# Two layer norms and the input's rounding moved from VectorE to ScalarE in an eight-tile decoder block, with a new order of the convolution's hops and of the closing part

## The chip, the cores and the metric

One core of one Trainium2 chip runs the whole program. The time is device microseconds of that core; lower is better. Engines are named as in the profile: PE (TensorE), DVE (VectorE), ACT (ScalarE), POOL (GpSimd) and SP (SyncE, which issues the DMAs here).

## What is computed

The input x has 8 sequences of 256 tokens and 512 features. One decoder block of three parts is applied, each followed by a layer norm over the residual sum:

```python
x = _layernorm(x + mixer(x))        # rmsnorm, ternary in-projection with 8-bit activations, 4-tap convolution,
                                    # dt/B/C projections, gated recurrence, silu, 8-bit out-projection
x = _layernorm(x + wkv(k=x, v=ctx)) # running weighted average over the tokens
x = _layernorm(x + ffn(x))          # ternary W1, gelu, ternary W2, 4-bit rounding with one scale for all of y
def _layernorm(x, eps=1e-05):
    m = jnp.mean(x, -1, keepdims=True); v = jnp.var(x, -1, keepdims=True)
    return (x - m) / jnp.sqrt(v + eps)
```

The 8-bit roundings are per token: scale by 127 over the token's largest absolute value, round, clip. The scale of the last 4-bit rounding is the maximum over the whole output, so the last norm can't start before the last sequence's feed-forward part has ended.

## The kernel before

A tile b is one sequence (two halves of 128 tokens on the partitions, or 512 or 1024 channels in blocks of 128). Every engine has a list of steps written out by hand: a `prologue`, a `body(b)` for b = 1 to 5, and a `drain`; `at(step, b)` skips what lies outside 0 to 7. One `body(b)` handles three tiles at different depths: the projections and convolution of b+2, the recurrence of b+1, the mixer's end of b, and the wkv end and the feed-forward of b-1. Engines meet through counting semaphores alone, so a step that waits holds up all that stands behind it in its own engine's list.

The path through the parts that matter here (lines of before):

- **The input of tile b+2.** POOL multiplies x by the norm weight into `xw` (`x_scaled`, L474) and computes the rms factor (L477, L479). DVE takes the row maximum (`x_maximum`, L1050) and in `x_quantised` works out the scale `sr` in four operations of 128x2 (L1056 to L1062), then scales and rounds by adding a large constant (L1065, two of 128x512) and subtracts it again into bf16 `xi` (L1068). PE transposes `xi` (L1545), ACT copies the result (`x_transposed`, L639), PE projects (L1527 with `w_in`), DVE evicts (`projected`, L1075).
- **The convolution.** ACT makes two taps of each of 8 channel blocks (`conv_tap`, L652 and L653), DVE the other two and the sum (`conv`, L1082 to L1089). Then come what is called the hops here: PE transposes to tokens (`conv_tokens`, L1568), DVE takes the maximum and scale (`conv_scales`, L1096 to L1100), ACT rounds (`conv_rounded`, L658), PE transposes back (`conv_channels`, L1578), ACT subtracts the constant (L664); each of these is done for the two halves of the tokens, in one PSUM area `two` that many steps share. PE spreads the row scales (L1534), ACT copies them (`row_scales`, L672, L673), and the next projections (`products`, L1527 with `w_dt` and `w_x`) are evicted and clamped by DVE (`product_out`, L1116, L1122).
- **The mixer's end.** PE transposes y (L1611), DVE finds its scale (`y_scales`, L1193 to L1198), ACT rounds (`y_rounded`, L721), PE transposes back (L1623), ACT copies (L728), PE multiplies (`mixer_out`, L1634), DVE adds the residual into `xr` and takes mean and variance (L1215, L1203, L1206). POOL makes 1/sqrt(variance + eps) (`rsqrt`, L490, L492). DVE applies the norm (`mixer_norm`, L1225, two of 128x512).
- **wkv.** PE transposes (`keys`, L1641), ACT takes the exponential (L735), DVE multiplies by the values and runs the sums (`values`, `wkv_below`, `wkv_above`), ACT inverts the denominator (`denominator`, L741, L743), DVE finishes (`average`, L1158), PE transposes back (`average_back`, L1659), DVE adds and takes statistics (`mixed`, L1255, L1203, L1206), POOL again L490 and L492, DVE applies the norm (`mixed_norm`, L1261, two of 128x512).
- **Feed-forward.** PE transposes (`x2_transposed`, L1641), ACT makes the high half in fp16 (`x2_high`, L750), DVE the low half (`x2_low`, L1268). Then come eight pieces q. Of each, PE makes 256 hidden channels (`hidden`, L1677), ACT applies gelu, a scale and a rounding to fp16 (`gelu`, L761, L769, L771), POOL makes the low half (`hidden_low`, L485), and PE multiplies by W2 two pieces later (`output`, L1689). `ffn(b, q)` on PE is `hidden(b, q)` and then `output(b, q-2)`; `hidden(b, q)` waits for the gelu of piece q-1, and the scaling L769 of piece q for `output(b, q-2)`. DVE evicts (`ffn_out`, L1275, L1278).
- **The closing part.** After the last maximum (L1464 to L1469), ACT rounds the stored y of each tile (`last_rounded`, L933, L935), DVE adds and takes statistics (`last_sum`, L1475 to L1481), POOL makes the factor (L559, L561), DVE and ACT each normalise one half (`last_norm`, L1486 and L1487, L940), and SP stores.

PE's list in the middle of a body, as written out (L1769 to L1785):

```python
at(mixer_out, b);  at(ffn, b - 1, 1);  at(ffn, b - 1, 2);  at(keys, b)
at(ffn, b - 1, 3); at(ffn, b - 1, 4);  at(conv_tokens, b + 2, 0)
at(ffn, b - 1, 5); at(conv_tokens, b + 2, 1); at(ffn, b - 1, 6); at(conv_channels, b + 2, 0)
at(ffn, b - 1, 7); at(conv_channels, b + 2, 1); at(conv_rows, b + 2)
at(products, b + 2, DT_OUT, 0); at(ffn_last, b - 1); at(products, b + 2, DT_OUT, 1)
```

Of the kernel before, what the change touches and what calls it, by code (L numbers as in the profile page):

```python
# [32 lines left out]
P = 128  # L33
# [55 lines left out]
def build(nc, x, ctxt, win, wdt, wx, wout, w1, w2, pack, rows, out, x2_dram, y_dram):  # L89
    with ExitStack() as ctx:  # L90
# [106 lines left out]
        sm = sb("sm", [P, 64])  # L197
# [8 lines left out]
        ym = sm[:, 56:58]  # L206

# [46 lines left out]
        v1_done, rs1_done, x1_done = sig("v1_done"), sig("rs1_done"), sig("x1_done", 2)  # L254
# [10 lines left out]
        v2_done, rs2_done, x2_done = sig("v2_done"), sig("rs2_done"), sig("x2_done", 2)  # L265
# [181 lines left out]
        def _(pool):  # L447
# [39 lines left out]
            def rsqrt(b, ready, mv, rs, mid, done, eps):  # L487

                wait_apart(pool, pool_held, ready, b)
                g.tensor_scalar(rs, mv[:, :, 1], 1.0, eps, ALU.mult, ALU.add).then_inc(mid.sem, 1)  # L490
                wait(pool, mid, b)
                g.tensor_tensor(rs, rs, cst[:, 2:4], ALU.pow).then_inc(done.sem, 1)  # L492

            def mixer_rsqrt(b):
                rsqrt(b, ag1_done, mv1, rs1, v1_done, rs1_done, EPS / 4)

            def mixed_rsqrt(b):
                rsqrt(b, ag2_done, mv2, rs2, v2_done, rs2_done, EPS)
# [23 lines left out]
            def drain():  # L522
# [17 lines left out]
                hidden_low(6, 5)  # L540
                mixed_rsqrt(7)
                hidden_low(6, 6)
# [21 lines left out]
        def _(act):  # L564
# [70 lines left out]
            def x_transposed(b):  # L635
# [6 lines left out]
                s.activation(area["r1"], two[:, D:D + T], ACT.Identity, scale=ws["in"]).then_inc(r1_done.sem, 1)  # L642

# [129 lines left out]
            def prologue():  # L773
# [5 lines left out]
                weight("dt", range(count["dt"]))  # L779
                x_transposed(0)  # L780
# [15 lines left out]
                alpha(0, 1)  # L796
                x_transposed(1)
# [19 lines left out]
                y_rounded(0, 0)  # L817
                y_rounded(0, 1)
# [7 lines left out]
                conv_tap(2, 1)  # L826
                keys(0)
# [9 lines left out]
            def body(b):  # L837
# [22 lines left out]
                at(gelu, b - 1, 3)  # L860
                at(gelu, b - 1, 4)
                at(conv_rounded, b + 2, 0)
                at(gelu, b - 1, 5)
                at(conv_rounded, b + 2, 1)
                at(gelu, b - 1, 6)
                at(conv_channels, b + 2, 0)
                at(gelu, b - 1, 7)
                at(conv_channels, b + 2, 1)
# [5 lines left out]
            def drain():  # L874
# [3 lines left out]
                softplus_log(7, 1)  # L878
                alpha(7, 0)
# [10 lines left out]
                gelu(5, 1)  # L890
                gelu(5, 2)
# [991 lines left out]
```

## Time and profile before

| what | value |
|---|---|
| median of 3 runs | 1024.28 us (1024.25 to 1025.35) |
| the profiled execution | 1020.72 us, its span 1018.8 us |
| busy, share of the span | DVE 800.3 us (79%), ACT 676.8 us (66%), PE 627.3 us (62%), POOL 150.1 us (15%) |
| granted TensorE clock, mean | 0.831 of full speed |

The program has four stretches: about 336 us in which the weights are made ternary and tiles 0 to 2 are begun, five bodies of some 92 us, the drain up to 979 us and the closing part of 40 us. In a row of the timeline the first number is the start in us from the span's start and the second the duration; of a group that is merged the count stands behind it, and in brackets the idle time just before it with the instruction that ended it.

### The profile page before, as it was taken

How to read it: one execution, taken by the hardware profiler on the slowest of the kernel's cores; microseconds unless marked ns; L12 is line 12 of the kernel's file. 1: busy time of each engine (PE TensorE's matmuls, PEld its weight loads, DVE VectorE, ACT ScalarE, POOL GpSimd, SP SyncE). 2: the span in 40 equal slices, each digit the busy share in tenths (PEclk: the TensorE clock that was granted, in tenths of full speed). 3: DMA queues.
4: the chain of work that ended last, by engine and by line, in shares of the span. 5: the costliest groups of instructions: out<-in, count | busy, mean ns of one | idle time of the engine just before them, and what ended most of it. 6: DMA issues, size and time to landing. Idle time of an engine off the chain costs nothing.

```text
span 1018.8 us, 12446 instructions
## 1 busy us (share of the span) xinstructions
PE 627.3 (62%) x4290; PEld 468.8 (46%) x4298; DVE 800.3 (79%) x1274; ACT 676.8 (66%) x938; POOL 150.1 (15%) x151
## 2 busy tenths in 40 slices
PE   0304343161743958977896788778778976786920
PEld 0203232141632845665575567556655763454600
DVE  0834888987888789989999999999999999463137
ACT  7785837348442658767785877678587865666636
POOL 1100100000000102210311221031112104122214
PEclk9956676556875879989997999899899988888965
DMA  9600424000100020011002000200200020150004
GB/s 355 286 0 1 165 104 165 1 0 3 60 1 0 2 82 1 1 68 36 1 2 104 1 1 0 103 0 1 83 0 0 1 83 1 45 224 1 2 0 165
DMA packets 16142, 54.63 MB, mean 54 GB/s; under 512 B 1504, under 2 KB 1504, under 8 KB 13024
## 3 DMA queue, kind: packets, MB, share of 16 engines
q1 hardware_dynamic: 16096, 54.04, 14.1%
q8 instruction: 26, 0.43, 0.2%
q14 instruction: 20, 0.16, 0.1%
HBM read 44.08 MB, written 9.96 MB: 53 GB/s over the span
## 4 chain that ended last, share of the span: by engine, by line
DVE 36%; PE 25%; issue 19%; ACT 17%; POOL 2%; DMA 1%; DVEq 0%; POOLq 0%; ACTq 0%; SPq 0%
PE bigs L1527 8%; PE pair L1689 6%; PE hid L1677 5%; ACT work L589 3%; DVE work L1174 3%; DVE work L1116 3%; DVE work L1168 3%; DVE work L1181 2%; DVE sm L1193 2%; DVE sm L1096 2%; PE two L1641 1%; DVE work L1004 1%; PE two L1611 1%; DVE work L1143 1%; ACT work L652 1%
## 5 line engine op out<-in xcount | busy, mean ns | idle before, releaser
L1677 PE MATMUL hid<-work,w_late 128*128 128x256 f16 x1024 | 135.4, 291 | 25.7 <-ACT work L761 25.7
L1677 PEld LDWEIGHTS hid<-work,w_late 128*128 128x128 f16 x1024 | 105.7, 104 | 52.0 <-ACT work L761 31.1
L1689 PE MATMUL pair<-w_late,work 128*128 128x512 f16 x512 | 124.6, 390 | 6.7 <-POOL work L485 6.7
L1527 PE MATMUL bigs<-work,w_x 128*128 128x256 bf16 x1024 | 124.2, 282 | 5.3 <-DVE work L1116 5.3
L1527 PEld LDWEIGHTS bigs<-work,w_x 128*128 128x128 fp8e4 x1024 | 104.0, 102 | 20.8 <-issue 5.8
L485 POOL TENSOR_TENSOR work<-work 128x512 f16<-128x512 f32 x64 | 84.1, 1314 | 170.9 <-ACT work L771 170.9
L761 ACT ACTIVATE work<-hid,pk,sc 128x256 f32<-128x256 f32 x128 | 65.5, 556 | 22.9 <-PE hid L1677 17.1
L1116 DVE TENSOR_TENSOR work<-bigs,work 128x512 f32<-128x512 f32 x96 | 62.5, 682 | 22.3 <-PE bigs L1527 21.4
L1689 PEld LDWEIGHTS pair<-w_late,work 128*128 128x128 f16 x512 | 51.1, 100 | 59.7 <-POOL work L485 8.0
L769 ACT ACTIVATE work<-work,sc 128x512 f32<-128x512 f32 x64 | 46.3, 723 | 35.3 <-PE pair L1689 33.3
L490 POOL TENSOR_SCALAR sm<-sm 128x2 f32<-128x2 f32 x16 | 7.7, 484 | 416.2 <-DVE sm L1206 416.2
L1527 PE MATMUL bigs<-work,w_dt 128*128 128x256 bf16 x512 | 66.6, 295 | 3.8 <-issue 2.7
L1527 PE MATMUL bigs<-work,w_in 128*128 128x256 bf16 x256 | 37.4, 311 | 42.5 <-DVE work L1116 28.6
L652 ACT ACTIVATE work<-work,pk 128x256 f32<-128x256 f32 x64 | 37.6, 588 | 36.5 <-DVE work L1075 25.0
L1527 PEld LDWEIGHTS bigs<-work,w_dt 128*128 128x128 fp8e4 x512 | 54.2, 107 | 16.1 <-issue 6.4
L1527 PEld LDWEIGHTS bigs<-work,w_in 128*128 128x128 bf16 x256 | 27.1, 111 | 52.5 <-issue 23.5
L721 ACT ACTIVATE work<-two,rnd,sm 128x1024 f32<-128x1024 f32 x14 | 16.9, 1205 | 48.6 <-DVE sm L1197 48.6
L658 ACT ACTIVATE work<-two,rnd,sm 128x1024 f32<-128x1024 f32 x16 | 19.3, 1205 | 42.1 <-DVE sm L1100 42.1
L1174 DVE TENSOR_TENSOR_SCAN work<-work 128x256 f32<-128x256 f32 x64 | 46.2, 783 | 0.0
L1122 DVE TENSOR_SCALAR work<-work 128x1024 f32<-128x1024 f32 x48 | 43.8, 913 | 1.7
L1568 PE MATMUL two<-ident,work 128*128 128x128 f32 x128 | 22.5, 332 | 34.6 <-DVE work L1089 20.5
L771 ACT ACTIVATE work<-work 128x512 f16<-128x512 f32 x64 | 40.3, 630 | 2.0
(203 smaller groups left out, 1497.2 us busy)
## 6 DMA issues: line engine op xcount, KB each, us to landing
work<-x SPq DMA_DIRECT2D x16, 512.0 KB, 5.5
work<-w SPq DMA_DIRECT2D x8, 1024.0 KB, 4.7
work<-wx SPq DMA_DIRECT2D x7, 1024.0 KB, 23.9
w_late<-wdt SPq DMA_DIRECT2D x4, 1024.0 KB, 13.9
work<-ctxt SPq DMA_DIRECT2D x8, 512.0 KB, 4.0
out<-work SPq DMA_DIRECT2D x8, 512.0 KB, 2.8
x_dram<-work SPq DMA_DIRECT2D x6, 512.0 KB, 3.1
work<-x_dram SPq DMA_DIRECT2D x6, 512.0 KB, 10.1
```

Source lines behind the costliest of these rows:

```text
L485: g.tensor_tensor(hl[:, o], h[:, o], hh[:, o], ALU.subtract).then_inc(hl_done.sem, 1)
L589: s.activation(junk, raw[name][c // 2][:, (c % 2) * CH // 2:(c % 2 + 1) * CH // 2], ACT.Abs, accum_out=part[name][:, c:c + 1]).then_inc(ab ...
L652: s.activation(xc[:, m], xp[:, m, 0:T], ACT.Identity, scale=pcol("cw", TAPS * m), bias=pcol("cb", m)).then_inc(tap0_done.sem, 1)
L761: s.activation(h[:, m % 4], hid[i][:], ACT.Gelu, bias=pcol("b1", m), scale=a1_scale).then_inc(gelu_done.sem, 1)
L769: s.activation(h[:, o:o + 2], h[:, o:o + 2], ACT.Identity, scale=hscale).then_inc(hs2_done.sem, 1)
L771: s.activation(hh[:, o:o + 2], h[:, o:o + 2], ACT.Copy).then_inc(hh_done.sem, 1)
L1116: t.tensor_tensor(dst[:, 2 * k:2 * k + 2], big[use % NB][:], rows_of(area[r], 2), ALU.mult)\
L1122: t.tensor_scalar(s, s, high, low, ALU.min, ALU.max).then_inc((zc_done, bc_done, cc_done)[n].sem, 1)
L1174: t.tensor_tensor_scan(ah[:, m], al[:, m], ah[:, m], initial=0.0, op0=ALU.mult, op1=ALU.max)\
L1527: last = t.matmul(big[use % NB][:, j], w[:, k, n0 + j * P:n0 + (j + 1) * P], rhs[:, k], start=(k == 0), stop=(k == kn - 1))
L1677: last = t.matmul(hid[i][:], w1v[:, k, m * P:(m + 1) * P], part_[:, k], start=(k == 0 and n == 0), stop=(k == KD - 1 and n == 1))
L1689: last = t.matmul(pair[i][:], part_[:, o, i * P:(i + 1) * P], w2v[:, m], start=(m == 0 and n == 0), stop=(m == KH - 1 and n == 1))
```

## The change

Four steps go from DVE's list to ACT's, each as an `Identity` activation with a scale and a bias: `mixer_norm`, `mixed_norm`, and the large operations of `x_quantised`, which are called `x_rounded` on ACT (the four small ones stay on DVE, in the body right behind `x_maximum`). For the norms the bias is minus mean times the factor, and POOL makes it: `rsqrt` has two instructions more, and the norm waits for both results. The hops of the convolution stand one feed-forward piece earlier on PE and on ACT. The drain has a new order on DVE, ACT and PE, and the closing part starts three roundings ahead and sums two tiles ahead of the norms.

```diff
-            def rsqrt(b, ready, mv, rs, mid, done, eps):
+            def rsqrt(b, ready, mv, rs, nm, mid, done, eps):
                 wait_apart(pool, pool_held, ready, b)
                 g.tensor_scalar(rs, mv[:, :, 1], 1.0, eps, ALU.mult, ALU.add).then_inc(mid.sem, 1)
-                wait(pool, mid, b)
+                g.tensor_scalar(nm, mv[:, :, 0], -1.0, 0.0, ALU.mult, ALU.add).then_inc(mid.sem, 1)
+                wait(pool, mid, b, 1)
                 g.tensor_tensor(rs, rs, cst[:, 2:4], ALU.pow).then_inc(done.sem, 1)
+                wait(pool, mid, b, 2)
+                wait(pool, done, b, 1)
+                g.tensor_tensor(nm, nm, rs, ALU.mult).then_inc(done.sem, 1)
...
# ACT
+            def x_rounded(b):
+                wait(act, xs_done, b)
+                for i in range(TT):
+                    s.activation(xw[:, i], xw[:, i], ACT.Identity, scale=sr[:, i:i + 1], bias=rnd[:, 0:1]).then_inc(xf_done.sem, 1)
+                wait(act, xf_done, b)
+                wait(act, onx_full, b - 1)
+                s.activation(xi, xw, ACT.Identity, bias=rnd[:, 1:2]).then_inc(xi_done.sem, 1)
+            def mixed_norm(b):
+                wait(act, rs2_done, b)
+                for i in range(TT):
+                    s.activation(x1_of(b)[:, i], x1_of(b)[:, i], ACT.Identity, scale=rs2[:, i:i + 1], bias=nm2[:, i:i + 1]).then_inc(x2_done.sem, 1)
...
# ACT, body
                 at(softplus_log, b + 1, 1)
+                at(mixed_norm, b - 1)
                 at(alpha, b + 1, 0)
                 at(y_rounded, b, 0)
                 at(x2_high, b - 1)
                 at(alpha, b + 1, 1)
+                at(x_rounded, b + 2)
                 at(y_rounded, b, 1)
...
                 at(tanh, b + 1)
+                at(mixer_norm, b)
                 at(gelu, b - 1, 1)
...
# ACT, closing part
             last_rounded(0)
             last_rounded(1)
+            last_rounded(2)
             for j in range(B):
-                if j + 2 < B:
-                    last_rounded(j + 2)
+                if j + 3 < B:
+                    last_rounded(j + 3)
                 last_norm(j)
...
# DVE, body
-                at(mixed_norm, b - 1)
                 at(y_scales, b, 0)
                 at(x_maximum, b + 2)
+                at(x_quantised, b + 2)
                 at(ffn_out, b - 2)
...
# DVE, closing part
             last_sum(0)
-            for j in range(1, B):
+            last_sum(1)
+            for j in range(2, B):
                 last_sum(j)
-                last_norm(j - 1)
+                last_norm(j - 2)
+            last_norm(B - 2)
             last_norm(B - 1)
...
# PE, drain
             ffn(6, 5)
+            ffn(6, 6)
             average_back(7)
-            ffn(6, 6)
             ffn(6, 7)
             x2_transposed(7)
```

ACT's list in the first half of a body, before and with the change. L697 and L724 are the exponentials of `alpha`, L721 and L748 `y_rounded`, L750 and L777 `x2_high`, L669 is `mixed_norm`, L653 and L656 are `x_rounded`. Before:

```order
L697 ACT_TABLE_LOAD [waits hs_done]
L697 ACTIVATE work<-work,sc 128x256 [waits dt_done]
L697 ACTIVATE work<-work,sc 128x256 x3
L721 ACTIVATE work<-two,rnd,sm 128x1024 [waits m3_done]
L750 ACTIVATE work<-two 128x1024 [waits w_full]
```

and now:

```order
L669 ACTIVATE work<-work,sm 128x512 [waits rs2_done]
L669 ACTIVATE work<-work,sm 128x512
L724 ACT_TABLE_LOAD [waits hs_done]
L724 ACTIVATE work<-work,sc 128x256 [waits dt_done]
L724 ACTIVATE work<-work,sc 128x256 x3
L748 ACTIVATE work<-two,rnd,sm 128x1024 [waits m3_done]
L777 ACTIVATE work<-two 128x1024 [waits w_full]
```

The norm and its wait for POOL stand ahead of the table load, the four exponentials and the rounding of y.

ACT's list in the prologue where tile 0's y is rounded (L721, L748) and tile 2 is begun. Before:

```order
L697 ACT_TABLE_LOAD
L697 ACTIVATE work<-work,sc 128x256 [waits dt_done]
L697 ACTIVATE work<-work,sc 128x256 x3
L721 ACTIVATE work<-two,rnd,sm 128x1024 [waits m3_done] x2
L728 ACTIVATE work<-two,rnd 128x8x128 [waits y_full] x2
```

and now:

```order
L724 ACTIVATE work<-work,sc 128x256 x3
L748 ACTIVATE work<-two,rnd,sm 128x1024 [waits m3_done]
L653 ACTIVATE work<-work,rnd,sm 128x512 [waits xs_done]
L653 ACTIVATE work<-work,rnd,sm 128x512
L656 ACTIVATE work<-work,rnd 128x1024 [waits onx_full,xf_done]
L748 ACTIVATE work<-two,rnd,sm 128x1024 [waits m3_done]
L755 ACTIVATE work<-two,rnd 128x8x128 [waits y_full] x2
```

The rounding of tile 2's x stands between the two roundings of tile 0's y, while DVE's prologue still has the scale of tile 2 behind `y_scales(0, 1)`.

PE's list in a body, from `keys` (L1641, L1654) on. L1677 and L1690 are `hidden`, L1689 and L1702 `output`, L1568 and L1581 `conv_tokens`. Before:

```order
L1641 MATMUL two<-ident,work 128x128 x8
L1677 MATMUL hid<-work,w_late 128x256 x16
L1689 MATMUL pair<-w_late,work 128x512 x8
L1677 MATMUL hid<-work,w_late 128x256 x16
L1689 MATMUL pair<-w_late,work 128x512 x8
L1568 MATMUL two<-ident,work 128x128 x8
```

and now:

```order
L1654 MATMUL two<-ident,work 128x128 x8
L1690 MATMUL hid<-work,w_late 128x256 x16
L1702 MATMUL pair<-w_late,work 128x512 x8
L1581 MATMUL two<-ident,work 128x128 x8
L1690 MATMUL hid<-work,w_late 128x256 x16
L1702 MATMUL pair<-w_late,work 128x512 x8
```

The first transpose of the convolution comes behind piece 3 instead of piece 4, and the three others each move by one piece too, so that one piece stands behind each hop.

## Rows read from the trace of the kernel before

**Rows 1.** Busy time by stretch: stretch, its us, then PE, PEld, DVE, ACT, POOL, clock, DMA.

```profile
612.00:704.00 92.00, 72.70 (x536) 55.15 (x535) 86.76 (x138) 67.50 (x99) 17.19 (x15) 0.94 0.08 28
...
668.40:702.40 34.00, 27.54 (x198) 19.76 (x199) 32.79 (x47) 25.39 (x41) 11.63 (x9) 1.00 0.00 0
```

**Rows 2.** Groups by line, whole program: busy us, mean ns, idle before and releaser.

```profile
L1225 DVE TENSOR_SCALAR work<-work,sm 128x512 f32<-128x512 f32 x16 | 13.1, 861 | 6.1 <-POOL sm L492 6.1
L1261 DVE TENSOR_SCALAR work<-work,sm 128x512 f32<-128x512 f32 x16 | 8.0, 538 | 2.4 <-POOL sm L492 2.4
L1065 DVE TENSOR_SCALAR work<-work,sm 128x512 f32<-128x512 f32 x16 | 7.1, 484 | 0.3
L1068 DVE TENSOR_SCALAR work<-work 128x1024 bf16<-128x1024 f32 x8 | 5.6, 694 | 0.3
```

**Rows 3.** The same view, activations on ACT (two of the closing part, one of gelu).

```profile
L769 ACT ACTIVATE work<-work,sc 128x512 f32<-128x512 f32 x64 | 46.3, 723 | 35.3 <-PE pair L1689 33.3
...
L940 ACT ACTIVATE work<-work 128x512 f32<-128x512 f32 x8 | 6.5, 813 | 11.5 <-DVE work L1486 11.5
L935 ACT ACTIVATE work<-work,rnd 128x1024 f32<-128x1024 f32 x8 | 9.2, 1148 | 0.3
```

**Rows 4.** Timeline of DVE, first half of body 4.

```profile
629.34 2.78 DVE L1122 TENSOR_SCALAR work<-work 128x1024 f32<-128x1024 f32 x1
632.05 0.99 DVE L1261 TENSOR_SCALAR work<-work,sm 128x512 f32<-128x512 f32 x2
...
638.61 1.23 DVE L1268 SCALAR_TENSOR_TENSOR work<-two,work 128x1024 f16<-128x1024 f32 x1
...
644.39 0.88 DVE L1065 TENSOR_SCALAR work<-work,sm 128x512 f32<-128x512 f32 x2
```

**Rows 5.** Timeline of ACT, the same stretch.

```profile
628.91 1.70 ACT L697 ACTIVATE work<-work,sc 128x256 f32<-128x256 f32 x4
634.59 1.20 ACT L721 ACTIVATE work<-two,rnd,sm 128x1024 f32<-128x1024 f32 x1 [3.97 <-DVE sm L1197]
```

**Rows 6.** Timeline of POOL, the same stretch.

```profile
628.57 0.69 POOL L492 TENSOR_TENSOR sm<-sm,cst 128x2 f32<-128x2 f32 x1
629.22 2.36 POOL L474 TENSOR_TENSOR work<-work,norm_b 128x1024 f32<-128x1024 f32 x1
```

**Rows 7.** Timeline of PE, middle and end of body 4.

```profile
651.02 4.81 PE L1527 MATMUL bigs<-work,w_x 128*128 128x256 bf16 x32
...
701.40 2.78 PE L1527 MATMUL bigs<-work,w_dt 128*128 128x256 bf16 x24
```

**Rows 8.** Timeline of DVE, second half of body 4.

```profile
669.33 1.63 DVE L1225 TENSOR_SCALAR work<-work,sm 128x512 f32<-128x512 f32 x2 [1.05 <-POOL sm L492]
```

**Rows 9.** Timeline of ACT, second half of body 4.

```profile
668.38 1.00 ACT L761 ACTIVATE work<-hid,pk,sc 128x256 f32<-128x256 f32 x2
...
687.43 1.20 ACT L658 ACTIVATE work<-two,rnd,sm 128x1024 f32<-128x1024 f32 x1 [3.49 <-DVE sm L1100]
...
701.61 0.47 ACT L672 ACTIVATE work<-two,sc 128x256 f32<-128x256 f32 x1 [0.80 <-PE two L1534]
```

**Rows 10.** Timeline of ACT, prologue, tiles 0 and 2.

```profile
40.02 1.00 ACT L639 ACTIVATE work<-two 128x1024 bf16<-128x1024 bf16 x1
...
269.30 1.21 ACT L721 ACTIVATE work<-two,rnd,sm 128x1024 f32<-128x1024 f32 x1 [2.83 <-DVE sm L1197]
```

**Rows 11.** Timeline of DVE and PE at the same place.

```profile
269.30 0.15 DVE L1056 TENSOR_TENSOR sm<-sm 128x2 f32<-128x2 f32 x1
...
270.56 1.97 PE L1623 MATMUL two<-ident,work 128*128 128x128 f32 x8 [2.94 <-ACT work L721]
```

**Rows 12.** Timeline of PE, drain.

```profile
929.97 1.97 PE L1659 MATMUL bigs<-ident,work 128*128 128x128 f32 x8 [7.73 <-DVE work L1161]
...
944.10 3.66 PE L1677 MATMUL hid<-work,w_late 128*128 128x256 f16 x32
```

**Rows 13.** Timeline of DVE, closing part.

```profile
992.56 0.16 DVE L1486 SCALAR_TENSOR_TENSOR work<-work 128x1 f32<-128x1 f32 x1 [5.40 <-POOL work L561]
...
996.44 1.28 DVE L1475 SCALAR_TENSOR_TENSOR work<-work,sm 128x1024 f32<-128x1024 f32 x1
```

More of the change, by code:

```diff
@@ L642, in x_transposed, with mixer_norm @@
                 s.activation(area["r1"], two[:, D:D + T], ACT.Identity, scale=ws["in"]).then_inc(r1_done.sem, 1)
+            def x_rounded(b):
[5 more added lines that the diff above has]
+                s.activation(xi, xw, ACT.Identity, bias=rnd[:, 1:2]).then_inc(xi_done.sem, 1)
+            def mixer_norm(b):
+                wait(act, rs1_done, b)
+                if not last(b):
+                    wait(act, x2_out, b - 1)
+                    wait(act, w_full, b - 1, 3)
+                for i in range(TT):
+                    s.activation(x1_of(b)[:, i], xr[:, i], ACT.Identity, scale=rs1[:, i:i + 1], bias=nm1[:, i:i + 1]).then_inc(x1_done.sem, 1)
+            def mixed_norm(b):
+                wait(act, rs2_done, b)
+                for i in range(TT):
+                    s.activation(x1_of(b)[:, i], x1_of(b)[:, i], ACT.Identity, scale=rs2[:, i:i + 1], bias=nm2[:, i:i + 1]).then_inc(x2_done.sem, 1)
             def conv_tap(b, half):
@@ L893, in drain @@
                 gelu(5, 3)
[L894 to L895 removed]
                 silu(7, 0)
                 silu(7, 1)
[L898 to L899 removed]
+                gelu(5, 4)
                 y_rounded(7, 0)
@@ L1062, in x_quantised @@
                 t.tensor_tensor(sr, sr, rst, ALU.mult).then_inc(xs_done.sem, 1)
-                wait(dve, xs_done, b, 4)
-                for i in range(TT):
-                    t.tensor_scalar(xw[:, i], xw[:, i], sr[:, i:i + 1], ROUND, ALU.mult, ALU.add).then_inc(xf_done.sem, 1)
-                wait(dve, xf_done, b)
-                wait(dve, onx_full, b - 1)
-                t.tensor_scalar(xi, xw, ROUND, None, ALU.subtract).then_inc(xi_done.sem, 1)
             def projected(b):
@@ L1217, in mixer_out @@
                 statistics(b, xr, bn1, mv1, (out_read, 0), st1_done, ag1_done)
-            def mixer_norm(b):
-                wait(dve, rs1_done, b)
-                if not last(b):
-                    wait(dve, x2_out, b - 1)
-                    wait(dve, w_full, b - 1, 3)
-                for i in range(TT):
-                    t.tensor_scalar(x1_of(b)[:, i], xr[:, i], mv1[:, i, 0:1], rs1[:, i:i + 1], ALU.subtract, ALU.mult)\
-                        .then_inc(x1_done.sem, 1)
             def wkv_below(b):
@@ L1444, in drain @@
                 mixed(6)
-                mixed_norm(6)
+                mixer_out(7)
+                x2_low(6)
                 ffn_out(5)
-                x2_low(6)
-                mixer_out(7)
-                mixer_norm(7)
                 values(7)
```

70 lines of the change are left out of this document (34 added, 36 removed).

## The prediction

> **What bounds the kernel now.** I read the busy times by stretch first. In body 4 [rows 1] DVE is busy for 86.8 of 92 us, ACT for 67.5 and PE for 72.7: DVE is the bound, by a little. Then I read the groups that the change takes from DVE [rows 2]: L1225, L1261, L1065 and L1068 are 13.1 + 8.0 + 7.1 + 5.6 = 33.8 us, with 6.1 + 2.4 us of waiting for POOL ahead of the norms. That the sum of an engine shrinks is not the gain, so the rest comes from the timelines of one body, where I ask at each step which wait ends last.
>
> **What leaves DVE in a body.** Three gaps close [rows 4, 8]. The norm at 632.05 takes 0.91 us (its two parts overlap a little). The rounding of x from 644.39 on takes 1.53 us (0.88 + 0.69, less the overlap). The norm at 669.33 takes 1.55 us, and 1.05 us of waiting ahead of it goes too. Together 5.0 us. If nothing else were late, five bodies would give 25 us.
>
> **What comes to ACT.** The nearest rows to the new activations are those of the closing part [rows 3]: 128x512 with a scale and a bias from memory 0.81 us, 128x1024 with a bias 1.15 us. Back to back they overlap by some 0.09 us, so a norm is 1.54 us, and the rounding of x 0.72 + 0.81 + 1.15 = 2.7 us: 5.8 us a body for 3.8 us of DVE's own work. All are Identity, and the trace shows no table load between a gelu and its scaling, an Identity too, so I add none (the bound, if a norm cost one, is 1.28 us more each). ACT then has 73.3 us of work a body, under any period forecast here. It is not the bound by its sum, but perhaps by its order.
>
> The Trainium skill speaks against the move (ScalarE: Activation LUTs, section Rules for kernel authors): plain multiplies and adds belong on VectorE, not on ScalarE. By the rows it is right about the size, 0.81 against 0.54 us for one half of a norm; by it alone the five bodies would cost 10 us (2.0 each), where the waits below give 17.5. The sum goes by who is waited for.
>
> **First half of a body, +0.3 us.** POOL finishes the factor at 629.26 [rows 6]. It now issues two instructions more. The multiply by the factor is shown nowhere; between 0.2 us (L490 is as small) and 0.7 us (L492, the same shape and operands) I take 0.7, as L492 is nearest, and with the smaller instruction and gaps the norm on ACT starts at 630.3 to 630.7. ACT stands idle from 630.6 to 634.59 before it rounds y [rows 5], but now the norm (1.54) and then the four exponentials with their load (1.28 + 1.7 = 3.0) fall into that gap: 630.5 + 4.5 = 635.0 against 634.59, so `y_rounded`, and through PE and `x2_high` also `x2_low` at 638.61 [rows 4], come 0.3 us later (0.1 to 0.6). DVE's 0.91 us is thus lost here, to ACT. Between the scale of y and `x2_low` DVE has x's maximum, the four small operations and `ffn_out`, some 5 us, which fits if POOL's product for x is not late.
>
> **Middle of a body.** The rounding of x leaves DVE 1.5 us here, with the gap and the +0.3 some 2 us earlier at the recurrence. On ACT it lies between 640.3 and 643, where ACT waits for `y_scales` anyway: no cost. But PE's C products run from 651.02 for 4.81 us [rows 7] behind ACT's `y_channels`, which has not moved. DVE comes to their second half 0.75 us too early and also meets `projected` sooner. I keep 1.1 us at `mixer_out`.
>
> **Second half, the term that decides.** Statistics end 1.1 us earlier; POOL's four instructions end at about 669.1, ACT's norm at 670.65. So the gelu of piece 1 starts at 670.65 instead of 668.38 [rows 9]: 2.3 us **later**. DVE on the other hand goes straight on into the convolution, 3.7 us earlier. From there the hops bind. Before, ACT has 25.4 us of work in the 34 us from 668.40 to 702.40 [rows 1], and its longest waits are those for the convolution's scales: 3.49 us at 687.43 [rows 9] and 1.50 us at the next. DVE's lead and the earlier place of the hops remove the first. Walking the eight pieces with the durations of that stretch (a gelu piece on ACT 2.35 us, which is L761 twice in 1.00, L769 0.72 [rows 3] and L771 0.63; on PE 3.45; a transpose 0.9, a rounding 1.1, keys 4.2 with two table loads): rounding of half 0 at 682.8, of half 1 at 687.8 (1.5 us idle, DVE's `prefix` stands ahead), back-transposes at 691.3 and 694.7, the last gelu ends at 699.2, `row_scales` at 699.2 instead of 701.61, and the DT products start at 698.3 instead of 701.40 [rows 7]. The second half of them is at 705.3 instead of 708.9. So the period falls from 92.1 to about 88.6 us, 3.5 us a body, and PE and ACT, not DVE, hold the rest of the 5.0.
>
> Bounds of this term: 5.0 if DVE stays the bound, 1.7 if the two norms' POOL chains cost 1 us more each than I took (POOL's small instructions show up to 0.96 us where DVE works beside them).
>
> **Prologue, +1.8 us.** Tile 0: the rounding of x stands on ACT ahead of L639 at 40.02 [rows 10], 2.7 us and a PE transpose later; most of it passes under DVE's ternary weights, +0.9. Tile 1: DVE loses 1.5 us while nothing on ACT is waited for, -1.5. Tile 2: ACT's order puts x's rounding between the two roundings of y, but DVE makes tile 2's scale only from 269.30 on [rows 11], just when ACT would do the second rounding [rows 10]. It now waits until 270.1, rounds x until 272.8 and y until 274.0; PE's transposes at 270.56 [rows 11] wait for both. That is +3.4, and PE's queue behind it holds the C products, so DVE gets them 3.4 us later. The norm of tile 0 leaves DVE, -0.9. Sum +1.9, rounded with the rest to +1.8; bounds 0 and +4.
>
> **Drain, -3.7 us.** DVE's norms there cost 0.9 to 1.8 us each, ACT's copies with the longer POOL chain 1.5 us more in each of the three chains of waits. Against that the order helps: `mixer_out(7)` no longer waits behind norm and `ffn_out`, and piece 6 of tile 6 fills the 7.73 us for which PE waits at 929.97 [rows 12], 3.45 us of PE work that is no longer behind it. Following it through, the first hidden product of tile 7 starts at 940.6 instead of 944.27, the row at 944.10 [rows 12]. Bounds -6 and 0.
>
> **Closing part, -3.3 us.** POOL comes back only at 991.5, so DVE waits 5.40 us before the first norm [rows 13] after two sums. Now a third sum (2.9 us) fits into that wait. From there each tile costs 3.35 us (992.56 plus the first sum to 996.44), and five instead of six are left. Bounds -2.5 and -3.4.
>
> **The sum.** 1.8 - 5 x 3.5 - 3.7 - 3.3 = -22.7; with +0.3 for the first half that the drain begins with, outside the five periods, -22.4 us. The profiled execution took 1020.7 us (span 1018.8), so it would take 998.3. The median of the runs is 3.6 us above it, and the same subtraction gives 1024.3 - 22.4 = **1001.9 us**. A measurement of this kernel can tell about 0.2%, 2 us, from no change.
>
> **Rivals.**
> - *DVE gets all of it.* Speaking for it: the clamp L1122 took 2.78 us at 629.34, beside POOL's L474 from 629.22 to 631.6, instead of its usual 0.69 [rows 4, 6]. With POOL's two instructions more, L474 starts about 1 us later and the clamp would be through before it: 2.1 us more. If ACT's hops keep up as well, 5.0 to 7.1 us a body, 25 to 35 us, ends at 985 to 994. Against it: ACT's gap at 630.6 is full in either case. The Trainium skill has this as a rule (SBUF — State Buffer, section Who interferes with whom): the pair of ports that VectorE and GpSimd share is an exclusive lock. The 2.78 us row agrees. Chance 0.12.
> - *Half the gain.* The lengthened POOL chains, or DVE running into the C products harder, leave 1.7 us a body: 1.8 - 8.5 - 3.7 - 3.3 + 0.3 = -13.4, 1011 us. For it: each norm has one more hop to another engine. Chance 0.20.
> - *The pieces lose their start and never recover it* (slower). If the earlier hops wait for DVE as the late ones did, the 2.3 us by which the first gelu of each body is late stay: +11.5, +1.8, +0.3 and a drain that gains nothing, -3.3: 1034.6. The place is ACT's stretch from the first gelu to `row_scales`, with 34.0 - 25.4 = 8.6 us of slack: from the point at which less than 2.3 us of that can be taken out, a body gets longer. Against it: the two waits for DVE alone are 5.0 us, and DVE comes 3.7 earlier. Chance 0.05.
> - *The change doesn't do what it says for the bodies:* PE's chain through the products and hops was the bound beside DVE, and the bodies stay at 92: +1.8 - 3.7 - 3.3, 1019. Against it: DVE's idle is 5 us a body. Chance 0.05.
> - The forecast's own case, with the bounds of POOL's multiply and of prologue and drain, 996 to 1008 us, has the remaining 0.58.
>
> The range for 8 in 10 runs from 993 to 1012: it takes in the forecast's case, the half gain and the upper end of DVE's. Faster 0.93, within 0.2% 0.02, slower 0.05.
>
> **What would show it.** Right: `x2_transposed` (L1654 in the new lines) every 88.6 us; DVE under 83 us busy in a body, with new waits at the C products and the DT products; L669 starts 2.2 to 2.6 us after the statistics; the first gelu of a body right behind the mixer norm, the roundings of the convolution without a wait of 3 us for DVE; L653 of tile 2 with a wait of 3 us in front of the second L748; the third sum of the closing part ahead of the first L1486. Wrong: a period above 91 or below 87, or ACT idle at the convolution's roundings as before.

## The result, and the profile after

The changed kernel takes 1017.89 us (median of 4 runs, 1016.09 to 1018.74), the kernel before 1024.7 us (4 runs): ratio 0.9926, 95% interval 0.9902 to 0.9949. It is faster by 0.7%, some 7 us, where the prediction had 22, and lies outside its range (993 to 1012). The profiled execution took 1018.74 us (span 1016.6), and the one of before 1020.7: the first is 0.85 us above its median and the second 4 us below, so the traces show only 2.0 us of the 7.

The period of a body is read from `x2_transposed`, L1641 before and L1654 now. Before, it starts at 360.41 in body 1 and at 818.03 in the drain, five periods of 91.5 us on average (the 92.1 of the prediction is body 4's; the last of the five is 90.0). After, in the timeline of PE:

```profile
363.48 1.77 PE L1654 MATMUL two<-ident,work 128*128 128x128 f32 x8 [3.20 <-ACT work L748]
...
814.43 1.94 PE L1654 MATMUL two<-ident,work 128*128 128x128 f32 x8 [3.20 <-ACT work L748]
```

That is 450.95 / 5 = 90.2 us, so the bodies gave 6.7 us where 17.5 were forecast. The single periods alternate: 89.67, 90.89, 89.65, 91.09, 89.65 us.

**First half of a body.** Timeline of DVE in body 4:

```profile
627.23 0.69 DVE L1156 TENSOR_SCALAR work<-work 128x1024 f32<-128x1024 f32 x1
...
636.85 1.23 DVE L1287 SCALAR_TENSOR_TENSOR work<-two,work 128x1024 f16<-128x1024 f32 x1 [1.69 <-ACT work L777]
```

The clamp that took 2.78 us beside POOL's product [rows 4, 6] takes 0.69: it is through before that product starts, as the first rival had it. DVE then waits at `x2_low`, as foreseen.

**Second half.** Busy time by stretch (stretch, its us, then PE, PEld, DVE, ACT, POOL, granted clock, DMA share, GB/s):

```profile
612.00:704.00 92.00, 75.80 (x542) 56.99 (x541) 82.81 (x134) 73.87 (x106) 18.62 (x19) 0.91 0.08 29
...
664.00:668.00 4.00, 0.00 (x0) 0.00 (x0) 4.00 (x9) 1.98 (x4) 3.35 (x5) 0.93 0.00 0
668.00:674.00 6.00, 5.58 (x22) 3.21 (x23) 5.93 (x11) 3.30 (x6) 1.40 (x1) 0.50 0.00 0
```

PE does nothing from 664 to 668 us, and in the six microseconds after it the granted clock is 0.50, the lower of its two levels (1.2 GHz). The timeline of PE shows what that does:

```profile
660.48 1.91 PE L1690 MATMUL hid<-work,w_late 128*128 128x256 f16 x16
668.42 3.59 PE L1690 MATMUL hid<-work,w_late 128*128 128x256 f16 x16 [6.03 <-ACT work L788]
671.81 3.12 PE L1702 MATMUL pair<-w_late,work 128*128 128x512 f16 x8
...
674.76 1.04 PE L1654 MATMUL two<-ident,work 128*128 128x128 f32 x8
```

The same 16 products of a hidden piece take 1.91 us before the gap and 3.59 after it; the output piece takes 3.12 where full clock gives 1.89. The idle time is 5.90 to 6.04 us in all five bodies, and the two groups after it take 5.1 to 6.7 us together where 3.8 is full clock. The two bodies in which the output piece is slow for most of its length (3.03 and 3.12 us) are those with the longer periods. The idle time ends with the gelu of piece 1 on ACT, and that stands behind the norm (POOL's and ACT's timelines):

```profile
663.28 0.96 POOL L491 TENSOR_SCALAR sm<-sm 128x2 f32<-128x2 f32 x1 [31.94 <-DVE sm L1240]
...
665.68 0.55 POOL L497 TENSOR_TENSOR sm<-sm 128x2 f32<-128x2 f32 x1
...
666.40 1.52 ACT L664 ACTIVATE work<-work,sm 128x512 f32<-128x512 f32 x2 [2.02 <-POOL sm L497]
...
667.82 1.00 ACT L788 ACTIVATE work<-hid,pk,sc 128x256 f32<-128x256 f32 x2
...
674.97 0.73 ACT L796 ACTIVATE work<-work,sc 128x512 f32<-128x512 f32 x1 [2.35 <-PE pair L1702]
```

The last row is ACT waiting in its turn for PE's slow output piece, 2.35 us. ACT had already waited 1.14 us for the slow hidden piece. The keys (674.76) come 41.1 us after `x2_transposed`, where before it was 36.6.

**Prologue**, timelines of ACT and PE at tile 2, as forecast:

```profile
269.88 1.52 ACT L653 ACTIVATE work<-work,rnd,sm 128x512 f32<-128x512 f32 x2 [3.61 <-DVE sm L1102]
...
272.48 1.19 ACT L748 ACTIVATE work<-two,rnd,sm 128x1024 f32<-128x1024 f32 x1
...
273.73 1.97 PE L1636 MATMUL two<-ident,work 128*128 128x128 f32 x8 [6.31 <-ACT work L748]
```

against 270.56 for the same transposes [rows 11].

**Drain**, timeline of PE:

```profile
925.85 3.59 PE L1690 MATMUL hid<-work,w_late 128*128 128x256 f16 x16 [4.68 <-ACT work L788]
929.24 2.41 PE L1702 MATMUL pair<-w_late,work 128*128 128x512 f16 x8
931.49 1.04 PE L1672 MATMUL bigs<-ident,work 128*128 128x128 f32 x8
...
943.92 3.66 PE L1690 MATMUL hid<-work,w_late 128*128 128x256 f16 x32
```

The last row answers to 944.10 of [rows 12] (3.66 us, 32 products): the row alone is 0.2 us earlier, after bodies that had brought 3.6.

**Closing part**, timeline of DVE: a third sum, a shorter wait, and the last norm at 1011.19:

```profile
987.15 1.28 DVE L1486 SCALAR_TENSOR_TENSOR work<-work,sm 128x1024 f32<-128x1024 f32 x1
...
992.74 0.16 DVE L1497 SCALAR_TENSOR_TENSOR work<-work 128x1 f32<-128x1 f32 x1 [2.66 <-POOL work L566]
...
1011.19 0.16 DVE L1497 SCALAR_TENSOR_TENSOR work<-work 128x1 f32<-128x1 f32 x1 [0.58 <-POOL work L566]
```

The wait [rows 13] shrinks from 5.40 to 2.66 us.

### The profile page after: what moved, and what is told of

The parts are those of the page before. It is cut to its first block, busy times and chain, and to the rows that moved or that the text cites. A ratio compares the mean times of both kernels' runs of the same rounds, so it can differ in the third digit from the quotient of the medians.

```text
span 1016.6 us, 12508 instructions
## 1 busy us (share of the span) xinstructions
PE 630.2 (62%) x4298; PEld 469.8 (46%) x4298; DVE 765.1 (75%) x1218; ACT 719.9 (71%) x994; POOL 159.8 (16%) x183
## 4 chain that ended last, share of the span: by engine, by line
PE 34%; DVE 26%; ACT 20%; issue 16%; POOL 3%; DMA 0%; DVEq 0%; POOLq 0%; ACTq 0%; SPq 0%
PE bigs L1540 10%; PE pair L1702 8%; PE hid L1690 7%; DVE work L1215 3%; ACT work L594 3%; DVE work L1202 2%; PE two L1591 2%; DVE sm L1130 2%; DVE work L1150 2%; DVE work L1208 2%; PE two L1654 1%; ACT work L724 1%; PE two L1624 1%; ACT L724 1%; ACT work L748 1%
## 5 line engine op out<-in xcount | busy, mean ns | idle before, releaser
L1690 PE MATMUL hid<-work,w_late 128*128 128x256 f16 x1024 | 144.6, 303 | 47.9 <-ACT work L788 45.3
L1690 PEld LDWEIGHTS hid<-work,w_late 128*128 128x128 f16 x1024 | 109.6, 109 | 77.7 <-ACT work L788 50.4
L1702 PE MATMUL pair<-w_late,work 128*128 128x512 f16 x512 | 125.9, 393 | 8.6 <-POOL work L486 8.6
L1702 PEld LDWEIGHTS pair<-w_late,work 128*128 128x128 f16 x512 | 51.7, 102 | 63.2 <-POOL work L486 10.4
L1540 PE MATMUL bigs<-work,w_in 128*128 128x256 bf16 x256 | 35.9, 302 | 29.4 <-DVE work L1150 20.2
L1130 DVE TENSOR_REDUCE sm<-two 128x1 f32<-128x1024 f32 x16 | 19.4, 1215 | 36.3 <-PE two L1581 36.3
L1215 DVE TENSOR_TENSOR_SCAN work<-work,cst 128x256 f32<-128x256 f32 x64 | 45.4, 771 | 0.0
L1581 PE MATMUL two<-ident,work 128*128 128x128 f32 x128 | 22.8, 333 | 31.9 <-DVE work L1123 20.5
L685 ACT ACTIVATE work<-two,rnd,sm 128x1024 f32<-128x1024 f32 x16 | 19.2, 1199 | 33.0 <-DVE sm L1134 33.0
L1208 DVE TENSOR_TENSOR_SCAN work<-work 128x256 f32<-128x256 f32 x64 | 42.4, 725 | 0.0
```

The costliest lines, as they stand in the source:

```text
L1130: t.tensor_reduce(m, two[:], axis=AX.X, op=ALU.max, apply_absolute_value=True).then_inc(m2_done.sem, 1)
L1208: t.tensor_tensor_scan(ah[:, m], al[:, m], ah[:, m], initial=0.0, op0=ALU.mult, op1=ALU.max)\
L1215: t.tensor_tensor_scan(al[:, m], al[:, m], oneb, initial=P_START, op0=ALU.mult, op1=ALU.mult).then_inc(pp_done.sem, 1)
L1540: last = t.matmul(big[use % NB][:, j], w[:, k, n0 + j * P:n0 + (j + 1) * P], rhs[:, k], start=(k == 0), stop=(k == kn - 1))
L1690: last = t.matmul(hid[i][:], w1v[:, k, m * P:(m + 1) * P], part_[:, k], start=(k == 0 and n == 0), stop=(k == KD - 1 and n == 1))
L1702: last = t.matmul(pair[i][:], part_[:, o, i * P:(i + 1) * P], w2v[:, m], start=(m == 0 and n == 0), stop=(m == KH - 1 and n == 1))
```

## The experiments

Each was timed in rounds beside the kernel before on the same chip; the median of that kernel in them was 1024.6 to 1025.2 us, and a difference of less than about 2 us between two of the experiments is not clear of the noise. Theory A: the idle PE comes back at half its clock and the whole second half waits for it. Theory B: the lateness of the gelu itself costs the time. Theory C: the bodies are bound elsewhere.

**Filling PE's idle time** with products that nothing reads:

```diff
+            def fill(b):
+                wait(pe, y_done, b - 1)
+                for _ in range(44):
+                    t.matmul(pair[0][:, 0:T], w1v[:, 0, 0:P], w1v[:, 0, 0:T], start=True, stop=True)
                 at(ffn, b - 1, 1)
+                at(fill, b - 1)
                 at(ffn, b - 1, 2)
```

> The changed kernel, and in bodies 1 to 5 PE runs 44 more products (128x256, results overwritten and used nowhere) while it waits for the gelu of piece 1, so that its 5.9 to 6.0 us of idle time before the hidden product of piece 2 become about 1. Nothing else moves, and no wait is taken away. Theory A (the idle PE comes back at half its clock: 3.6 us instead of 1.91 for the 16 products, 2.1 to 3.1 instead of 1.89 for the next 8, and ACT, keys and hops wait for them): these groups go back to 1.91 and 1.89 us, ACT's waits for them (1.14 and 1.5 to 2.35 us) go, the period of a body falls from 90.2 to 87.6 to 88.6, and the kernel takes 1005 to 1010 us. Theory B (the lateness of that gelu itself costs the time, the slow products are hidden): the groups are fast again but the period stays at 90 to 91, 1016 to 1019 us.

Measured 1007.64 us (ratio 0.9821, 0.9796 to 0.9846). PE in body 4:

```profile
655.54 4.97 PE L1719 MATMUL pair<-w_late 128*128 128x256 f16 x44
...
661.73 1.92 PE L1690 MATMUL hid<-work,w_late 128*128 128x256 f16 x16 [1.23 <-ACT work L788]
...
663.49 1.89 PE L1702 MATMUL pair<-w_late,work 128*128 128x512 f16 x8
...
665.22 1.04 PE L1654 MATMUL two<-ident,work 128*128 128x128 f32 x8
```

No wait is taken away here; PE only does 5 us of useless work. The granted clock is 1.00 over this stretch (655 to 667 us), the products are back at 1.92 and 1.89 us, the keys come 38.2 us after `x2_transposed` instead of 41.1, and the five periods (363.31 to 804.12) average 88.2 us. Theory A holds: 10.3 us of the kernel's time were the clock (10.1 by the five periods).

**The gelu ahead of the norm** on ACT, which removes the wait and not its effect:

```diff
-                at(mixer_norm, b)
                 at(gelu, b - 1, 1)
+                at(mixer_norm, b)
```

> The changed kernel, and on ACT in bodies 1 to 5 the gelu of piece 1 stands ahead of the mixer norm instead of behind it, so it need not wait for POOL's four small operations. It starts at about 664.4 instead of 667.8 us in body 4, PE's hidden product of piece 2 follows after 2.6 instead of 6.0 us of idle time, and the keys come at 669 to 671 instead of 674.8. Theory A and B agree on the sign: both give 87.5 to 88.5 us a body, 1004 to 1010 us. Theory C (the bodies are bound elsewhere, by DVE's sum or the C products in the first half): the wait moves to the next place and the period stays over 89.5, 1014 to 1018 us.

Measured 999.27 us (0.9751, 0.9729 to 0.9774), better than expected; period 87.1 us. ACT and PE in body 4:

```profile
652.98 1.00 ACT L788 ACTIVATE work<-hid,pk,sc 128x256 f32<-128x256 f32 x2
...
653.59 1.92 PE L1690 MATMUL hid<-work,w_late 128*128 128x256 f16 x16 [2.50 <-ACT work L788]
...
655.31 1.50 ACT L664 ACTIVATE work<-work,sm 128x512 f32<-128x512 f32 x2
...
658.14 1.04 PE L1654 MATMUL two<-ident,work 128*128 128x128 f32 x8
```

The norm now finds its factor ready, and the keys come 34.9 us after `x2_transposed`. Of the 18.6 us against the changed kernel, 10.3 are what the fill alone gave; by subtraction the other 8.3 are the order itself. So theory B holds for the rest: both are true, and A is the larger. Theory C is refuted by both runs. The clock is not wholly out of it: behind the same gap of 2.5 us one body of the five still has a slow hidden piece (3.41 us).

**The norm of the bodies on DVE again** (removed from ACT's list, put behind `finite(b + 1, 0)` in DVE's, with the old code):

> The changed kernel with the mixer norm of bodies 1 to 5 computed on DVE again, at its place of before (after the first half's `finite`), the rest as changed: mixed norm and roundings of x on ACT, hops early. ACT's gelu of piece 1 then waits for no norm, as in the run with the gelu first, but DVE has 1.55 us of work and about 1 us of waiting for POOL more in a body. Theory A (the order around the norm was the loss, not the norm's 0.54 us a half more on ACT): the idle before PE's hidden product of piece 2 falls to 2.5 us or less, the product takes 1.91 us again, the period is 88 to 89.8 us, 1.5 to 2.5 us longer than with the norm on ACT behind the gelu (87.14), and the kernel takes 1007 to 1016 us. Theory B (DVE has slack in the second half): the period equals that of the run with the gelu first, 87.1, 999 to 1001 us. Theory C (the norm's place on ACT is as good as on DVE): 1017 to 1019 us.

The letters in this expectation are its own. Measured 1016.75 us (0.9915, 0.9901 to 0.9928), a little above the range of its theory A and level with the changed kernel. The period is 90.45 us. It comes about in another way (POOL, DVE and PE in body 4):

```profile
666.08 2.46 POOL L486 TENSOR_TENSOR work<-work 128x512 f16<-128x512 f32 x2
...
666.35 2.47 DVE L1257 TENSOR_SCALAR work<-work,sm 128x512 f32<-128x512 f32 x2 [1.54 <-POOL sm L497]
...
678.62 1.11 PE L1589 MATMUL two<-ident,work 128*128 128x128 f32 x4 [3.77 <-DVE work L1122]
...
679.52 3.62 PE L1698 MATMUL hid<-work,w_late 128*128 128x256 f16 x16
```

The piece behind the gap of PE is fast in four bodies of five (1.92 us in body 4), as its theory A said, but DVE loses 1.54 + 2.47 = 4.0 us to the norm, where the expectation had some 2.55: the wait for POOL's factor is longer, and then POOL's low halves run beside the norm. The convolution is late, and in four of the five bodies PE idles 3.7 to 3.8 us for it and comes back at half clock there.

**The hops**, put back in the changed kernel, and put in alone in the kernel before (ACT's and PE's lists of a body):

```diff
                 at(gelu, b - 1, 3)
-                at(conv_rounded, b + 2, 0)
                 at(gelu, b - 1, 4)
+                at(conv_rounded, b + 2, 0)
...
                 at(ffn, b - 1, 3)
-                at(conv_tokens, b + 2, 0)
                 at(ffn, b - 1, 4)
+                at(conv_tokens, b + 2, 0)
```

(and so on for the other three hops; in the second run with the signs turned.)

> The changed kernel with the convolution's transposes and roundings back at their places of before (one feed-forward piece later, on ACT and PE), all else as changed. If the earlier hops earn what the prediction said, DVE now waits 3 to 4 us more for the first transposes and the period grows by 2 to 3.5 us to 92.2 to 93.7: 1028 to 1035 us. If they earn nothing since ACT and PE are late anyway: 1016 to 1020 us.

> The kernel before, with the convolution's transposes and roundings one feed-forward piece ahead in the bodies (on ACT and PE) and nothing else of the change. If DVE is the bound of the kernel before, its scales come no earlier for it, ACT and PE wait for them with a gelu queued behind, and the time is that of before or up to 1 us a body more: 1023 to 1029 us. Rival: ACT's late roundings were themselves part of what DVE waited for, and the hops alone give 1 to 2 us a body: 1014 to 1019 us.

Measured 1030.38 us (1.0054, 1.0036 to 1.0072) without them and 1029.22 us (1.004, 1.0027 to 1.0054) with them alone: both slower than either kernel. The group of DVE's maxima over the transposes in the five bodies (360 to 815 us; busy us, mean ns, idle before), changed kernel first, then with the hops back:

```profile
L1130 DVE TENSOR_REDUCE sm<-two 128x1 f32<-128x1024 f32 x10 | 12.1, 1209 | 9.6 <-PE two L1581 9.6
```

```profile
L1130 DVE TENSOR_REDUCE sm<-two 128x1 f32<-128x1024 f32 x10 | 12.1, 1210 | 35.6 <-PE two L1581 35.6
```

26 us more of waiting in five bodies, and the period is 93.3 us. With the hops alone it is ACT and PE that wait for DVE, whose norms are still ahead of the convolution (body 4):

```profile
686.49 1.11 PE L1568 MATMUL two<-ident,work 128*128 128x128 f32 x4 [3.77 <-DVE work L1089]
```

```profile
691.29 1.20 ACT L658 ACTIVATE work<-two,rnd,sm 128x1024 f32<-128x1024 f32 x1 [6.03 <-DVE sm L1100]
```

6.03 us against 3.49 [rows 9]. The two halves of the change cost time apart: all of it but the hops 6 us, the hops alone 4, and together they give 7.

**Half clock in the kernel before.** Its first piece behind a gap of 2.5 us is slow in some bodies and not in others (timeline of PE of the kernel before):

```profile
485.67 3.20 PE L1677 MATMUL hid<-work,w_late 128*128 128x256 f16 x16 [2.49 <-ACT work L761]
```

```profile
761.09 1.92 PE L1677 MATMUL hid<-work,w_late 128*128 128x256 f16 x16 [2.49 <-ACT work L761]
```

Would filling it help there too? The same `fill`, with 20 products, in the kernel before.

> The kernel before, and PE runs 20 products (128x256, results used nowhere) in its 2.5 us of idle time ahead of the hidden product of piece 2 in bodies 1 to 5. In its trace that product comes at half clock in bodies 1 to 3 (3.53, 3.20, 2.79 us) and at full clock in bodies 4 and 5 (1.92), with periods of 91.8, 91.8, 91.9 and 92.1, 90.0 us. If the half clock costs only where PE's pieces are what is waited for, and DVE is the bound here, nothing changes: 1023 to 1027 us. If it costs 1.5 us wherever it appears: 1018 to 1021 us.

Measured 1025.42 us (1.0008, 0.9996 to 1.002): nothing, though all five groups are at 1.92 us now. In bodies 1 and 2 this proves little, as there a later hidden piece, behind a gap of 1.95 us, is slow in its place (3.16 and 2.80 us). In body 3 no hidden piece is slow any more, and the period is 92.3 us where it was 91.9. So a slow product does not cost by itself, but only where someone waits for it.

**The prologue's rounding** of tile 2 (ACT's list):

```diff
                 y_rounded(0, 0)
-                x_rounded(2)
                 y_rounded(0, 1)
+                x_rounded(2)
```

> The changed kernel with the rounding of x of tile 2 in the prologue behind the second rounding of y instead of ahead of it. The prediction's term for it is 3.4 us, and the trace shows 3.5 from 297.9 us on: so 3 to 3.5 us faster, 1014 to 1015 us. Rival: what comes 3.5 us earlier waits again before the first body (DVE's convolution of tile 2 or the ternary weights are late next), and it is worth under 1 us: 1017 to 1018 us.

Measured 1014.16 us (0.9891, 0.987 to 0.9913), 3.7 us less than the changed kernel.

**The drain's order** (PE's list, then POOL's):

```diff
-                ffn(6, 6)
                 average_back(7)
+                ffn(6, 6)
...
-                hidden_low(6, 6)
                 mixed_rsqrt(7)
+                hidden_low(6, 6)
```

> The changed kernel with one thing of its drain moved: PE's `average_back(7)` stands ahead of the feed-forward piece 6 of tile 6, as before, and POOL's factor of the last mixed norm ahead of that piece's low half. In the trace DVE has the average ready at 925.4 us, and the transposes start only at 931.49, behind a hidden product of 3.59 and an output product of 2.41 us at half clock. If that order is what kept the drain's gain away: the transposes start at 925.5 to 926, the first hidden product of tile 7 at 937 to 939 instead of 943.9, 1012 to 1014 us. Rival: the chain through mixed norm, `x2_high` and the pieces of tile 6 takes the same time from either start, since ACT has three pieces to do in any case: 1017 to 1018 us.

Measured 1013.55 us (0.9885, 0.9868 to 0.9902), 4.3 us less than the changed kernel. PE:

```profile
924.85 1.97 PE L1672 MATMUL bigs<-ident,work 128*128 128x128 f32 x8 [4.27 <-DVE work L1195]
...
939.92 3.66 PE L1690 MATMUL hid<-work,w_late 128*128 128x256 f16 x32
```

**All repairs together**, with one more in the closing part, where the norm of tile 5 goes ahead of the last sum.

> All repairs together: the gelu of piece 1 ahead of the mixer norm, tile 2's rounding behind the second rounding of y, `average_back(7)` ahead of piece 6, and in the closing part the norm of tile 5 ahead of the last sum, so that the last three stores do not start within 2 us of each other. If they are independent, from 999.3 us: 3.7 for the prologue (as measured alone), 4 to 6 for the drain, 0.5 to 1 for the closing part: 989 to 991 us. If the prologue's or the drain's gain is lost in the next wait: 994 to 996 us.

Measured 991.8 us (0.9678, 0.9661 to 0.9695): faster than both kernels, by 3.2% and 26.1 us. The separate gains against the changed kernel, 18.6 + 3.7 + 4.3 = 26.6, add up to all of it; the closing part's own share is too small to see. This version also served to price the two other moves of the change, each undone in bodies 1 to 5.

> The version with all repairs (991.8 us), with the mixed norm of bodies 1 to 5 on DVE again, at its place of before. The prediction called this move worth nothing or -0.3 us a body, since ACT's gap is full either way; then the time stays at 990 to 993 us. If DVE is the bound there too, it costs 0.9 us of work, the wait for POOL and perhaps the clamp's 2.78 for 0.69 us beside POOL's product for x: 1 to 4 us a body, 997 to 1011 us.

> The version with all repairs (991.8 us), with the rounding of x in bodies 1 to 5 on DVE again (1.5 us), at its place of before, behind the second scale of y. The prediction kept 1.1 us of it at `mixer_out`; then five bodies cost 5.5 us: 996 to 999 us. Rival: PE's C products, for which DVE waits anyway, hide it: 991 to 993 us.

Measured 997.27 us (0.9733, 0.9718 to 0.9748) and 1001.42 us (0.9778, 0.9763 to 0.9793): the mixed norm on ACT is worth 1.1 us a body, not nothing, and the rounding of x 1.9, more than its 1.5 us of work and more than was expected. The part above 1.5 is for the most part PE's clock in `x2_transposed` (body 4, the version with all repairs first, then with the rounding on DVE):

```profile
619.48 1.09 PE L1656 MATMUL two<-ident,work 128*128 128x128 f32 x8 [3.20 <-ACT work L748]
```

```profile
625.28 1.97 PE L1664 MATMUL two<-ident,work 128*128 128x128 f32 x8 [3.20 <-ACT work L748]
```

In bodies 1 and 3 these transposes run at the same clock in both runs, and the periods differ by 1.6 and 1.5 us. In bodies 2 and 4 only the run with the rounding on DVE is slow there, and they differ by 2.4 and 2.3; in body 5 it is the other way round, and they differ by 0.6. The 1.1 us of the mixed norm is such a mean too (0.1 to 2.0 us in single bodies). Why that norm is worth anything shows in POOL's and DVE's timelines of the run with that norm on DVE:

```profile
616.86 2.35 POOL L475 TENSOR_TENSOR work<-work,norm_b 128x1024 f32<-128x1024 f32 x1
```

```profile
616.93 3.01 DVE L1285 TENSOR_SCALAR work<-work,sm 128x512 f32<-128x512 f32 x2
```

The norm starts with POOL's product for x and takes 3.01 us instead of 0.99 [rows 4], in all five bodies. The Trainium skill (SBUF — State Buffer, section Who interferes with whom) calls the port pair of VectorE and GpSimd an exclusive lock; the 3.01 us agrees.

**A filler where the clock was not the bound:** 20 products behind `x2_transposed` in the version with all repairs (`at(fill, b - 1)`, as above).

> The version with all repairs (991.8 us), and PE runs 20 products (128x256, results overwritten) in bodies 1 to 5 in its 2.56 us of idle time behind `x2_transposed`, where the 16 products of the first hidden piece then take 3.19 us, at half clock. If they take 1.91 us and what stands behind them (transposes of y, roundings, C products, for which DVE waits) moves up with them: 1.0 to 1.3 us a body, 985 to 988 us. If ACT's roundings are waited for there in any case: 991 to 993 us.

Measured 993.57 us (0.9704, 0.9687 to 0.972), not less than without it; the 1.8 us more are within the noise. PE in body 4:

```profile
621.90 3.71 PE L1721 MATMUL pair<-w_late 128*128 128x256 f16 x20
...
626.32 1.91 PE L1692 MATMUL hid<-work,w_late 128*128 128x256 f16 x16
...
636.25 4.68 PE L1542 MATMUL bigs<-work,w_x 128*128 128x256 bf16 x32
```

The hidden piece is fast, but the filler itself ran at half clock, and the C products now take 4.68 us where that version has 3.66; DVE waits 0.19 and 1.05 us for them and had not waited there. So it is in four of the five bodies (C products 4.63 to 4.99 us). Body 3 is the exception:

```profile
535.40 2.35 PE L1721 MATMUL pair<-w_late 128*128 128x256 f16 x20
...
548.07 3.66 PE L1542 MATMUL bigs<-work,w_x 128*128 128x256 bf16 x32
```

There the filler ran at full clock, the C products are fast, and the period is 86.2 us where the version without filler has 87.6. In the other four bodies it is 0.2 to 1.8 us longer than without. The slow stretch was moved, to a place that is waited for.

## Why the prediction was wrong

Between the two spans the forecast was -22.4 us and the traces show -2.2 (1018.8 to 1016.6). The misses below add up to the 20.2 between them: 10.8 in the bodies, 6.8 in the drain, 1.3 in the prologue, 1.3 in the closing part.

- **Second half of a body: the step that failed.** "On PE 3.45" for a gelu piece was a duration at full clock, and the walk carried it past a gap that the same step had made longer: it put the first gelu 2.3 us later and never asked what PE does in the meantime. PE idles 6.0 us instead of 2.5, comes back at half clock, and two groups that should take 3.8 us take 5.1 to 6.7. The wait itself was much as forecast: POOL's factor is ready 3.15 us after the statistics (3.0 in the walk), and the gelu starts 34.1 us after `x2_transposed` where it was 32.5. The miss in the traces is 10.8 us of the 17.5, and keeping PE busy gives 10.1 of them back: the bodies then give 16.8 us (457.6 to 440.8). That the rest comes so near to 17.5 is in part luck, by the next two points.
- **Parts within that sum.** The first half was forecast to keep none of the mixed norm and the middle 1.1 us of the rounding; undone in the repaired version they are worth 1.1 and 1.9 us a body (1.5 to 1.6 of the latter at equal clock). The rival "DVE gets all" had the mechanism of the clamp right (2.78 to 0.69 us). What was foreseen and is in the trace: `x2_low` waits for ACT, the roundings of x hide on ACT.
- **The base.** 3.5 us a body was counted from body 4's 92.1; the mean of the five is 91.5. That is 3 us too much over the bodies, made up for by the gains above.
- **The rule against the move** (the Trainium skill, ScalarE: Activation LUTs, section Rules for kernel authors: plain multiplies belong on VectorE) would have given a loss of 2.0 us a body (1.8 by the prediction's own terms, since 0.91 + 1.53 + 1.55 is 4.0 and not 3.8). With the norm of the bodies on either engine the time is the same, 1016.75 and 1017.89; with the gelu ahead of it ACT is the better place by 17 us. The measurement decides against the rule here, since DVE is slowed by POOL and ACT waits anyway.
- **Drain: -3.7 + 0.3 forecast, +3.4 found** (the lead of 3.60 us at 814.43 has shrunk to 0.18 in the row of tile 7's first hidden product). The step "piece 6 fills the 7.73 us" failed: its hidden product needs piece 5's gelu, which ACT has behind the denominator, so it does not fill the wait but starts as it ends, at half clock (3.59 + 2.41 us), and the transposes that everything waits for stand behind it. Turning the two around gives 4.3 us; the other 2.5 stay open. The trace has half-clock groups there too (2.77 and 2.76 us from 908.90 on), which was not tried apart.
- **Prologue: +1.8 forecast, +3.1 found.** The term of tile 2 was right (3.4; 3.7 measured by undoing it). Those of tiles 0 and 1 were right at first: DVE's first `projected` of tile 0 is 0.8 us later (46.57 against 45.76) and that of tile 1 0.8 us earlier (175.54 against 176.37). But ahead of tile 2 the traces differ by 0.2 us only, and 0.6 us of the lead is lost in tile 1's in-projection, behind a gap of 16.36 us in both kernels (timeline of PE, changed kernel first):

```profile
173.56 6.47 PE L1540 MATMUL bigs<-work,w_in 128*128 128x256 bf16 x32 [16.36 <-DVE work L1150]
```

```profile
174.39 5.85 PE L1527 MATMUL bigs<-work,w_in 128*128 128x256 bf16 x32 [16.36 <-DVE work L1116]
```

Both run at a granted clock of 0.50 up to 178 us, and the one that starts earlier runs so for longer. It is the step that failed once more; the other 0.7 us were not followed.
- **Closing part: -3.3 forecast.** DVE ends 3.3 us earlier, 3.1 of them against the end of PE's work. But the span goes on for 4.8 us after DVE's last instruction and not for 3.7, since three stores of 512 KB now become ready within 2 us of each other, where the first two of them were 3.3 us apart. With the norm of tile 5 ahead of the last sum it is 3.8 us again. The step left out what hangs behind the norms.
- **The rivals.** By time the likeliest of them was "the bodies unchanged, 1019" (0.05), but its mechanism is refuted, since DVE's waits in a body did close. "Half the gain" had 1.7 us a body, near the 1.3 measured, but not by its mechanism: POOL's chain is as long as the walk had it, and DVE does not run harder into the projections (it waits for none of the C products of body 4, and 0.36 and 0.18 us for the in-projection, as before). None of them had PE's clock. The chance of 0.05 for slower rested on the same walk; had the hops been left out, that side would have come true (1030 us).

## What to carry to other kernels

Where a change makes a wait longer on one engine, look at who idles behind it: for TensorE the price of a gap is the gap and the groups after it at half clock, if they are waited for. Give an instruction that waits for a third engine (here the norm, four small operations of POOL away) a place behind work that is ready, and find that place in the order of every engine that it passes. A filler in the gap is a good test of the clock's share, but the repair is the order: it gave 18.6 us where the filler gave 10.3.

## What the runs showed of the hardware

After 5.9 to 6.0 us without work PE's next hidden piece ran at half clock, in whole or for the most part (3.22 to 3.60 us instead of 1.91), in five bodies of five. After 2.5 us it did in three bodies of the kernel before and in one of the run with the gelu first, and not in the others, with the same gap and the same piece just ahead of it. So the row of a gap of this length does not tell what comes after it. The Trainium skill (TensorE: Matmul & The Clock Gate, section HAM oscillation — how this bites in real kernels) warns of loops in which each wait sends PE back to the lower clock; the five bodies agree. Filler products can themselves run slow (3.12 to 4.01 us for 20 in four bodies of the version with all repairs, against 2.35 us in the fifth and in the kernel before), and then they only shift the slow stretch.
